# Criss-cross attention on eight cores: copied keys for the column scores, and w_v loads at another place

## The diff under test

GpSimd copies three columns' keys into `k_cols` (two buffers, with partitions 64 to 127 zero), and the column scores read them there. `k_cols` and `w_v_raw` lie in memory that belonged to the DMA descriptor scratch, which is set to 1,024 bytes. The four w_v loads are issued in column steps 2 to 5, after that step's three column loads; the next stage's loads begin a step earlier, one a step.

```diff
-SBUF_BASE, SBUF_END = 16512, 229344
+DMA_SCRATCH = 1024
+LOW_BASE, SBUF_BASE, SBUF_END = DMA_SCRATCH + 128, 16512, 229344
-    PADS = 4 + XC
+    PADS = 6 + XC
-    EARLY = GC - 5
+    EARLY = GC - 6
+    low = Place(nc, LOW_BASE, SBUF_BASE)
+    w_v_raw = low.tensor("w_v_raw", [P, KC, C])
+    k_cols = [low.tensor(f"k_cols{i}", [P, S, H]) for i in range(2)]
-    w_v_raw = nc.alloc_sbuf_tensor_at("w_v_raw", [P, KC, C], FP32, offset=c.offset + 4 * KC * C)
...
-        early = ([lambda k=k: load_w_v(k) for k in range(KC)] + [lambda: load_exps(0)]
-                 + [lambda r=r: load_row(0, r) for r in range(R)] + [lambda: load_exps(1), lambda: load_row(1, S)])
+        early = ([lambda: load_exps(0)] + [lambda r=r: load_row(0, r) for r in range(R)]
+                 + [lambda: load_exps(1), lambda: load_row(1, S)])
         for i in range(2, GC):
+            for s in range(S):
+                load_xc(i, s)
+            if i - 2 < KC:
+                load_w_v(i - 2)
             if i == EARLY:
                 sp.wait_ge(col_scores_made, GC)
-            for s in range(S):
-                load_xc(i, s)
-                n = (i - EARLY) * S + s
-                if 0 <= n < len(early):
-                    early[n]()
+            if i >= EARLY:
+                early[i - EARLY]()
+        early[GC - EARLY]()
...
             nc.gpsimd.tensor_copy(q_cols[i % 2][0:D, :, :], kq[D:P, :].rearrange("d (h w) -> d w h", w=W)[
                 :, i * S:(i + 1) * S, :]).then_inc(q_cols_made, 1)
+            nc.gpsimd.tensor_copy(k_cols[i % 2][0:D, :, :], kq[0:D, :].rearrange("d (h w) -> d w h", w=W)[
+                :, i * S:(i + 1) * S, :]).then_inc(k_cols_made, 1)
...
             pe.wait_ge(q_cols_made, i + 1)
+            pe.wait_ge(k_cols_made, i + 1)
...
                 last = nc.tensor.matmul(bank[B_S[i % 2]][0:H, s * L:(s + 1) * L], q_cols[i % 2][:, s, :],
-                                        keys[:, i * S + s, :], start=True, stop=True)
+                                        k_cols[i % 2][:, s, :], start=True, stop=True)
...
-    nc = bass.Bass("TRN2", target_bir_lowering=False)
+    nc = bass.Bass("TRN2", target_bir_lowering=False, dynamic_dma_scratch_size=DMA_SCRATCH)
```

More of the change, by code:

```diff
@@ L189, in criss_cross_attention @@
     q_cols_made = sem("q_cols_made")
+    k_cols_made = sem("k_cols_made")
     col_scores_made = sem("col_scores_made")
@@ L401, in make_constants @@
                                     pattern=[[-1, L]], channel_multiplier=1).then_inc(consts_made, 1)
-        pads = ([q_cols[i][D:P, :, :] for i in range(2)] + [pt_cols[i][L:P, :] for i in range(2)]
+        pads = ([q_cols[i][D:P, :, :] for i in range(2)] + [k_cols[i][D:P, :, :] for i in range(2)] + [pt_cols[i][L:P, :] for i in range(2)]
                 + [xc[i][H:P, :] for i in range(XC)])
@@ L475, in _ @@
         pipeline(GR, [(0, project_kq), (-2, score_rows)])
-        keys = kq[:, :].rearrange("d (h w) -> d w h", w=W)
         def score_cols(i):
```

## The program it belongs to

```python
q = einsum('bhwc,cd->bhwd', x, Wq) + bq          # d = 64
k = einsum('bhwc,cd->bhwd', x, Wk) + bk
v = einsum('bhwc,cd->bhwd', x, Wv) + bv          # 512 channels
sv = einsum('bhwc,bgwc->bhwg', q, k)             # along the column
sv = where(eye, -1e30, sv)
sh = einsum('bhwc,bhuc->bhwu', q, k)             # along the row
a = softmax(concatenate([sv, sh], -1), -1)
y = einsum('bhwg,bgwc->bhwc', a[..., :96], v) + einsum('bhwu,bhuc->bhwc', a[..., 96:], v)
out = y * gamma + x
```

## Where the time went without the edit

| what | value |
|---|---|
| median of 3 runs | 537.71 us (537.11 to 556.81) |
| the profiled execution: span | 535.4 us (cores 530.0 to 535.4) |
| TensorE matmul busy | 515.5 us, 96% |
| VectorE busy | 315.8 us, 59% |
| ScalarE busy | 210.4 us, 39% |
| GpSimd busy | 81.7 us, 15% |
| granted clock of the slowest core | 0.981 |

### Profiler output for the unedited kernel

The page is one execution under the profiler, slowest core; times in us unless marked ns, Lnnn a source line. Parts: engine busy times, 40 slices in busy tenths (PEclk is TensorE's granted clock), DMA queues, the critical chain, the costliest instruction groups (busy, mean ns, idle before and its releaser), DMA issues.

```text
span 535.4 us, 11388 instructions; the slowest of 8 cores (530.0 to 535.4 us)
## 1 busy us (share of the span) xinstructions
PE 515.5 (96%) x3575; PEld 498.5 (93%) x3575; DVE 315.8 (59%) x533; ACT 210.4 (39%) x617; POOL 81.7 (15%) x93
## 2 busy tenths in 40 slices
PE   8889888999999999799999999999999999999997
PEld 5788777799999999799999999999999999999997
DVE  4899999566656565346555445554545555455542
ACT  5876677676777768452111221111111111211110
POOL 1056654322112120020000000000000000001000
PEclk9979999899999999699999999999999999999999
DMA  8999854236665566958677677776666767777533
GB/s 217 328 298 323 263 175 102 88 104 155 146 156 152 151 154 149 258 153 238 190 223 211 202 198 207 217 223 208 194 187 189 215 216 203 199 207 210 188 118 119
DMA packets 41481, 103.51 MB, mean 193 GB/s; under 512 B 5840, under 2 KB 14032, under 8 KB 41424
## 3 DMA queue, kind: packets, MB, share of 16 engines
q1 hardware_dynamic: 41424, 102.79, 66.3%
HBM read 80.35 MB, written 22.41 MB: 192 GB/s over the span
## 4 chain that ended last, share of the span: by engine, by line
PE 80%; DVE 8%; DMA 5%; issue 4%; SPq 3%; DVEq 0%
PE bank L570 16%; PE bank L517 14%; PE bank L589 13%; PE bank L590 13%; PE bank L594 12%; PE bank L487 5%; DVE q_rows L737 5%; DMA xc<-x 3%; PE bank L440 3%; SPq L292 2%; DMA xa<-xt 2%; PE bank L468 1%; DVE nmax_row L725 1%; PE bank L454 1%; PE bank L459 1%
## 5 line engine op out<-in xcount | busy, mean ns | idle before, releaser
L589 PE MATMUL bank<-mix_hi,w_v_hi 128*128 128x384 f32 x384 | 131.5, 342 | 0.0
L590 PE MATMUL bank<-mix_hi,w_v_lo 128*128 128x384 f32 x384 | 129.2, 336 | 0.0
L881 DVE SCALAR_TENSOR_TENSOR xo<-bank,bias_out,xo 128x384 f32<-128x384 f32 x96 | 59.0, 615 | 112.4 <-PE bank L594 112.4
L517 PE MATMUL bank<-pt_cols,xc 128*128 128x96 f32 x768 | 96.2, 283 | 3.8 <-DMA xc<-x 3.6
L679 ACT COPY pt_rows<-bank 96x384 f32<-96x384 f32 x24 | 11.4, 475 | 219.7 <-PE bank L440 219.6
L517 PEld LDWEIGHTS bank<-pt_cols,xc 128*128 128x128 f32 x768 | 92.9, 199 | 4.6 <-issue 4.3
L570 PEld LDWEIGHTS bank<-pt_rows,xr 96*128 96x128 f32 x768 | 88.9, 192 | 0.0
L570 PE MATMUL bank<-pt_rows,xr 96*128 96x96 f32 x768 | 88.9, 274 | 0.0
L594 PE MATMUL bank<-mix_lo,w_v_hi 128*128 128x384 f32 x384 | 82.3, 335 | 0.0
L590 PEld LDWEIGHTS bank<-mix_hi,w_v_lo 128*128 128x128 f32 x384 | 72.2, 188 | 0.0
L589 PEld LDWEIGHTS bank<-mix_hi,w_v_hi 128*128 128x128 f32 x384 | 72.1, 188 | 0.0
(11 more groups left out here) (62 smaller groups left out, 565.8 us busy)
## 6 DMA issues: line engine op xcount, KB each, us to landing
xc<-x SPq DMA_DIRECT2D x96, 192.0 KB, 3.4
xr<-x SPq DMA_DIRECT2D x96, 192.0 KB, 6.1
xo<-xt SPq DMA_DIRECT2D x24, 768.0 KB, 7.5
out<-xo SPq DMA_DIRECT2D x23, 768.0 KB, 3.8
xa<-xt SPq DMA_DIRECT2D x18, 768.0 KB, 10.0
xa<-xt SPq DMA_DIRECT2D x24, 192.0 KB, 6.5
row_exps<-e_rows SPq DMA_DIRECT2D x24, 144.0 KB, 4.3
e_in<-row_exps SPq DMA_DIRECT2D x24, 144.0 KB, 4.1
```

What stands on the lines that cost most here:

```text
L517: last = nc.tensor.matmul(bank[B_Z[s]][:, k * H:(k + 1) * H], xc[n % XC][:, k * P:(k + 1) * P], pt_cols[i % 2][:, s * H:(s + 1) * H], star ...
L589: nc.tensor.matmul(y, w_v[0][:, k, cols], mix_hi[g % 2][:, k, :], start=k == 0, stop=False)
L590: nc.tensor.matmul(y, w_v[1][:, k, cols], mix_hi[g % 2][:, k, :], start=False, stop=False)
L881: nc.vector.scalar_tensor_tensor(xo[g % 2][:, m, :], bank[C_Y[n % len(C_Y)]][:, 0:TOK], bias_out[:, m:m + 1], xo[g % 2][:, m, :], ALU.add, ...
```

## Expected

The prediction took TensorE, never resting in the column stage, as the bound there. From 537.7 us it took 11 for scores and 6 for the stage's end, and added 0.5 for the start: about 521 us, range 513 to 529.

## Timing with the edit

The edit saved 3.4% of the run time.

The changed kernel takes 518.24 us (median of 4 runs, 517.80 to 526.15). Its ratio to the kernel before is 0.966, with a 95% interval of 0.963 to 0.968. In the execution of 526.15 us one core took 524.6 us at a granted clock of 0.977 and the other seven 513.3 to 515.9 us; neither it nor the 556.81 us before enters a ratio in this document.

What follows compares the result with a forecast made beforehand.

Steps and rivals of the forecast that it cites:

- Scores slow because of the stride: Column stage: strided key columns make six score instructions take 0.98 us; with copied keys about 0.53 us, 0.45 us less.
- 25 steps at 0.45 us, 11 us: Saturated stretch of the column stage: some 25 of the 32 score steps each gain 0.45 us, 11 us together.
- The seven score steps at the start gain nothing: Column stage start: idle products fill seven steps, so no gain; key and query copies near the scores' pace lose up to 1 us.
- The end of the stage, 6 of 7.5 us: Column stage end: 3.6 us waiting for column tokens plus 3.9 us from the lowered clock; 6 us counted as gained.
- w_v's megabyte: Column stage end: the mix waits 3.6 us for column tokens behind four w_v loads, 1 MB, and the next stage's rows.
- a demand of 262 GB/s: Column stage end without w_v: 768 KB in about 2.9 us, just what the full queue moved; a little waiting may stay.
- The clock: Column stage end, 214 to 226 us: granted clock of 0.85 and then 0.50 costs 3.9 us more.
- The rival, 541 us by another cause of the slow scores and a starved start: Stride not the cause; key copies at 0.7 us pace first scores, TensorE starves, clock drops: about 541 us; no own chance.

## Looking back

### Why the prediction was right, and where its steps missed

The prediction was 521 us with a range of 513 to 529 us, faster by over 2% with a chance of 0.86; the changed kernel takes 518.24 us, 0.966 of before (0.963 to 0.968). The main cause of the gain is that TensorE now reads the moving operand of the column scores from neighbouring elements: six score instructions take 0.51 us instead of 0.98 us, in a stage where TensorE has no idle time. With the copied keys alone the kernel took 524.46 us, 0.974 of before. The second cause is the end of the column stage, where TensorE waits less for column tokens and keeps its clock: with the loads' new places alone the kernel took 531.05 us, 0.987 of before (0.984 to 0.991).

- **Scores slow because of the stride; 0.53 us a step foreseen.** Right: 0.51 us. When the scores read neighbouring elements of the old memory, with no copy, they also took 0.51 us, so it was neither the place nor its contents. With the copies 8 bytes apart they took 0.52 us, 12 bytes apart 0.77 us, a row's pitch of 384 bytes 0.98 us. The Trainium skill, Advanced Engine Details and Errata, section SBUF Cachelines, says that SBUF has 16-byte lines and that an access pattern needs at least two hits on a line to run at full rate. The runs agree: at 8 bytes two elements share a line and nothing is lost, at 12 bytes four elements lie in three lines, at 384 bytes each has its own. If by that rule every new line cost two elements' time, the estimate would be 0.51, 0.51, 0.77 and 1.02 us for 4, 8, 12 and 384 bytes; the last is 4% above what was measured, and 8 and 12 bytes were each measured in one execution.
- **25 steps at 0.45 us, 11 us.** Nearly: 10.5 us from the first column mix to that of step 25, the first step without scores. The steady step fell from 3.92 to 3.44 us, which would make 25 x 0.48 = 12 us; the first steps gave 1.5 us of it back, where TensorE now waited for VectorE (0.7 us) and ScalarE (0.5 us).
- **The seven score steps at the start gain nothing; up to 1 us lost, 0.5 us in the sum.** This step failed. From the first scores to the first mix it took 1.4 us less in the mean of all eight cores; on cores whose clock stayed whole there it went from 9.46 to about 8.16 us. The idle products follow the scores in TensorE's order and do not grow when the scores shrink, so the shorter scores did shorten this path. The copies' cost there is real, but of another kind than foreseen: TensorE waited at most 0.5 us for a key copy. Leaving the copies out shortened the way to the last scores by 1.5 us, and the profile shows small VectorE operations at 0.62 us instead of 0.15 us beside a running GpSimd copy, ending 0.02 us after it. The Trainium skill, GPSIMD Engine Reference, section Specifications, says that GpSimd shares its SBUF interfaces with VectorE, with contention for VectorE operations that have two SBUF inputs; the trace agrees, as those that grew have two.
- **The end of the stage, 6 of 7.5 us.** The gain was a little larger on the slowest core, 7.3 us (5.8 us in the mean of the cores). What there was to gain was more than 7.5 us: a core without any wait or fall of the clock (copies 8 and 12 bytes apart) took 21.25 us from the mix of step 25 to the first row mix, 8.8 us less than the slowest core before. The rows of waits hold only part of what the waits cost: before, the core whose clock stayed whole took 5.45 us more than that, with 3.8 us of waiting in its rows. Waiting for column tokens fell from 3.6 to 0.6 us, and the granted clock, which fell to half (1.2 of 2.4 GHz) on seven of eight cores, stayed whole on all.
- **The reason given for it, w_v's megabyte, was one part of two.** With w_v early but the row loads still bunched up to three a step the kernel took 521.56 us (0.973); with the loads spread one a step but w_v late 523.84 us (0.977). The end of the stage took 29.1 us in the mean of the cores with neither, 26.0 and 27.6 us with one, 22.35 us with both. In kernel time only both together are told apart from neither (0.966 against 0.974). The prediction set a demand of 262 GB/s against what the full queue moved, which was the right comparison with a slip in the units: the profile's 192 KB are 96 x 2,048 = 196,608 bytes, so four loads in 2.93 us ask for 268 GB/s, a little more than the 264 that the full queue moved, and a little waiting did stay (0.6 us on the slowest core). Three loads ask for 201 GB/s.
- **The clock.** The prediction took 3.9 us from the windows of the slowest core up to 226 us. The fall went on to 228.5 us, 10.2 us at half in all, which by the same sum is 5.1 us; it cost less. Before, the core with the clock at 1.00 throughout waited 3.8 us and took 26.70 us for this stretch, the slowest waited 3.6 us and took 30.05 us: 3.35 us for the fall. With w_v early and the rows bunched, two cores with 2.0 and 2.3 us of waiting took 28.25 us with the fall and 24.77 us without: 3.5 us.
- **The rival, 541 us by another cause of the slow scores and a starved start,** did not come about: the scores at 0.51 us rule its first part out, and TensorE waited at most 0.5 us for a key copy.

Both misses, the gain at the start and the larger one at the end, made the kernel faster than foreseen: 518 instead of 521 us. What stays open is why the clock falls on one core and not on another with the same waits.

### What to carry to other kernels

When the same matmul shape runs at two paces in one trace, compare the distance between the elements of its moving operand before anything else; for f32 a copy to neighbouring elements, or even to 8 bytes apart, by an engine with time to spare, paid 0.48 us for every six instructions here. Count the bytes that each step asks of DMA in the last steps of a stage: moving loads away and spreading the rest shortened this stretch by 6.7 us together and by 3.1 and 1.5 us apart, and only together did the kernel's time show it. Fill products behind a shortened instruction do not take up what it saves.

### What the runs showed of the hardware that was not expected

- VectorE's operations on 3 or 6 elements took 0.62 us beside a GpSimd copy of 64 x 288 elements, against 0.15 us without; from 107 to 190 us the mean of one of them (the sum of both softmax parts) rose from 161 to 495 ns:

```profile
L802 DVE TENSOR_TENSOR per_query<-per_query 96x6 f32<-96x6 f32 x12 | 5.9, 495 | 2.1 <-DVE per_query L795 1.9 <-ACT p_cols L656 0.2
```

It is not the number of copies alone: without key copies the neighbouring operation (the scaling of the row sums, 155 ns before) took 527 ns in the mean, since in the shorter step it ran beside the query copy.

- The granted clock fell to half behind waits of which none was longer than 0.9 us (2.0 us in all; w_v early with bunched rows), and stayed whole on another core of the same run with waits of up to 1.4 us and 3.55 us in all. With w_v late, one a step, the only core whose clock stayed whole in that stretch was the one that waited longest, 5.1 us in all.
- In two of the runs (the loads' new places alone, and neighbouring elements without copies) one core's clock was at half for 17 us at the start of the third stage, and that core took 8 us longer behind the column stage than the others. No run here shows why.
